# Causal mask moved from TensorE to VectorE, and exponentials transposed with 96 stationary columns

## The chip, the core and the metric

The kernel runs on one core of one Trainium2 chip. The metric is the device time of one execution in microseconds. TensorE (PE, its weight loads PEld), VectorE (DVE), ScalarE (ACT), GpSimd (POOL) and SyncE (SP) run their own instruction streams and meet at semaphores.

## What is computed

Images and tokens become 93 rows of 192 values in each of 32 sequences. Then comes one causal attention with 12 heads of 64, then a block with an ordinary attention (12 heads of 16) and a mixture of 8 experts with the best two chosen. The part that matters here:

```python
scores = jnp.einsum('bqhe,bkhe->bhqk', q, k) / math.sqrt(D_HEAD)
causal = jnp.tril(jnp.ones((s, s), dtype=bool))
scores = jnp.where(causal[None, None], scores, -jnp.inf)
pattern = jax.nn.softmax(scores, axis=-1)
z = jnp.einsum('bhqk,bkhe->bqhe', pattern, v)
# the second attention, without a mask
att = jax.nn.softmax(jnp.einsum('bhqd,bhkd->bhqk', q, k) * hd ** (-0.5), axis=-1)
```

## The kernel before

The program has stages: images and text (to about 135 us in the profile), both attentions with the routing (155 to 931 us), and the experts (from about 965 us). The change lies in the attention stage.

That stage works on *units*: four heads (UH) of one sequence, for the first attention (kind "a", causal) or the second (kind "b"). Each sequence has three units of each kind, 192 in all, 96 a and 96 b. `unit_at` puts one unit into each step, a and b in turn, b three sequences behind a; so at the start of the stage only a-units run and at its end only b-units. Sequences come in groups of four (G), eight groups. The 93 rows are padded to 96 (SL); S is 93.

A unit goes through the engines over four steps. Every engine runs the same step loop with its part written in a fixed order:

- **step t, TensorE**: first the transposes T of unit t-2 (line 1435), then the products with the values of unit t-3 (line 1452), then the *fills* of the step (`fills_of`: projections of the next group, output projections, turns of layer-norm rows, gate and rank; banks from a ring of four), and last `scores` of unit t. For an a-unit `scores` first writes the mask: two products of an identity and the mask in the fast FP32 format, 192 columns each (line 1415), into the two banks of `s_pair`, on which four products of 64 rows accumulate (line 1421). For a b-unit there are four products of 32 rows (line 1425). A product in FP32 is two instructions in the profile, a transpose and a mask product one.
- **step t+1, VectorE**: the negated row maxima of the four heads, from `s_pair` (line 1157), first in its step. **ScalarE**: first the copy of the transposed exponentials of the unit before (line 879), then four exponentials with the maxima as bias (line 886), from `s_pair` into `score`, a buffer for two units.
- **step t+2**: T, which reads 93 columns of each head's `score`, then ScalarE's copy into `eT`; **step t+3**: the products with the values, then VectorE's reciprocal (line 1179) and scaling (line 1182).

There is one `s_pair`. So the scores of unit k+1 wait for the exponentials of unit k (`exp_done`), and T of unit k waits for the same.

GpSimd builds the constants (lines 685 to 689 the mask and its copies) long before the stage; in the stage it raises variances to the power -1/2 and normalises rows. VectorE also evacuates projections and runs the two layer norms of each sequence and, once a group, the routing (lines 1084 to 1135).

Of the kernel before, what the change touches and what calls it, by code (L numbers as in the profile page):

```python
# [8 lines left out]
ALU = mybir.AluOpType  # L9
ACT = mybir.ActivationFunctionType  # L10
AX = mybir.AxisListType
# [29 lines left out]
SL = 96  # L41
# [33 lines left out]
def at_least(eng, sem, value):  # L75

    if not isinstance(value, int) or value > 0:
        eng.wait_ge(sem, value)
# [24 lines left out]

UNITS = {unit_at(t): t for t in range(STEPS) if unit_at(t)}
ORDER = {unit: k for k, unit in enumerate(UNITS)}


def seq_at(t, after):
# [40 lines left out]
def program(nc, t, out):  # L149
# [11 lines left out]
    with ctx:  # L161
        scope = [ctx]

        def sb(name, shape, dt=F32):
            return scope[0].enter_context(nc.sbuf_tensor(name, shape, dt))
# [4 lines left out]
        def psum(name, shape):  # L170
# [30 lines left out]
        g1col, b1col = sb("g1col", [HALF, 2]), sb("b1col", [HALF, 2])  # L201
        bo_row, pb_row = sb("bo_row", [SL, D]), sb("pb_row", [SL, D])
        gb_row = sb("gb_row", [SL, E])
        causal, causal_r, ident_r = sb("causal", [SL, 2, SL]), sb("causal_r", [SL, 2, SL]), sb("ident_r", [SL, SL])
        earlier = sb("earlier", [SL, SL])
        head_rows, parity = sb("head_rows", [HALF, HEADS // SIXES]), sb("parity", [HALF, 2])
        neg_half = sb("neg_half", [SL, G])
# [116 lines left out]
            f1_ready f1T_done f1T_ready merge_done blend_half merged sines_copied f2T_done f2T_ready feat_done gelu_done seg_chain text_ready  # L324
            text_stored0 text_stored1 attn_w_loaded attn_vec_ready qkv_w_loaded weights_split nT_hi
            h_loaded0 h_loaded1 h_loaded2 res_ready n1pb_ready
            fill_done fill_free0 fill_free1 fill_free2 fill_free3 score_done max_ready exp_done et_done et_out pv_done zinv_done z_out
            r_ready r_stored0 r_stored1 route gap_ready ex_ready  pos_ready rows_copied scattered0 scattered1 counts_done tables
            tables_ready tails_stored0 tails_stored1 spare_stored zero_rows_ready attn_end moe_ones
            xt_loaded0 xt_loaded1 xt_loaded2 xt_loaded3 xT_done xT_ready up_done0 up_done1 w1_copied0 w1_copied1 w2_copied hid_ready0 hid_ready1  # L330
# [292 lines left out]
        def _(pool):  # L623
            links = [0]

            def link(ins):

                links[0] += 1
                ins.then_inc(s["pool_chain"], 1)
                pool.wait_ge(s["pool_chain"], links[0])  # L630
# [36 lines left out]
            for whole, high, low in ((wq, wq_hi, wq_lo), (wk_, wk_hi, wk_lo), (wv, wv_hi, wv_lo)):  # L667
# [16 lines left out]
            link(pool.tensor_tensor(parity[:], parity[:], head_rows[:, 4:6], ALU.add))  # L684
            link(pool.memset(causal[:], 0.0))
            link(pool.affine_select(out=causal[:], in_=causal[:], compare_op=ALU.is_ge, fill=NEG, base=0,
                                    pattern=[[0, 2], [-1, SL]], channel_multiplier=1))
            link(pool.tensor_copy(causal_r[:].bitcast(F32R), causal[:]))
            link(pool.tensor_copy(ident_r[:].bitcast(F32R), ident[0:SL, 0:SL]))
            link(pool.memset(earlier[:], 1.0))  # L690
            link(pool.affine_select(out=earlier[:], in_=earlier[:], compare_op=ALU.is_gt, fill=0.0, base=0,
                                    pattern=[[1, SL]], channel_multiplier=-1))
# [23 lines left out]
            for par in range(2):  # L716
                pool.wait_ge(s[f"text_stored{par}"], 16 * (NT // 2))
            pool.wait_ge(s["img_stored"], 64)

            def normalise0(n, j):  # L720

# [73 lines left out]
        def _(act):  # L795
# [77 lines left out]
            def step(t):  # L873
                unit = unit_at(t - LAG_T)
                if unit:
                    k = ORDER[unit]
                    act.wait_ge(s["et_done"], k + 1)
                    at_least(act, s["pv_done"], k - 1)
                    act.copy(eT[0:S, k % 2, :], t_bank[0:S, 0:UH * SL]).then_inc(s["et_out"], 1)  # L879
                unit = unit_at(t - LAG_MAX)  # L880
                if unit:
                    k = ORDER[unit]
                    act.wait_ge(s["max_ready"], k + 1)
                    at_least(act, s["et_done"], k - 1)
                    for at in range(UH):
                        ins = act.activation(score[:, k % 2, at, 0:S], s_pair[0:SL, at // 2, at % 2 * SL:at % 2 * SL + S], ACT.Exp, bias=nmax[:, k % 2, at:at + 1])  # L886
                    ins.then_inc(s["exp_done"], 1)
                n, place = group_at(t, EX)
                if n is not None and place == 0:
                    act.wait_ge(s["gap_ready"], n + 1)  # L890
                    act.activation(rc["ex"][:], rc["gap"][:], ACT.Exp).then_inc(s["ex_ready"], 1)
                for label in fills_of(t):
                    what, n = label[0], label[1]
                    if what == "nT":
                        bank, free = filled(act, *label)
                        copy_nT(bank, n, label[2]).then_inc(s["nT_hi"], 1)
                    elif what == "q":
                        c = label[2]
                        bank, free = filled(act, *label)
                        act.activation(qT[:, n % 2, c, :], bank[:, 0:GT], ACT.Identity, bias=bq[:, c:c + 1], scale=DH1 ** -0.5).then_inc(free, 1)  # L900
                    elif what == "zT":
                        h = label[2]
                        bank, free = filled(act, *label)
                        act.copy(z1T[:, 3 * h:3 * h + 3, :].rearrange("p a b -> p (a b)"), bank[:, 0:3 * SL]).then_inc(free, 1)
                    elif what == "qk2":
                        bank, free = filled(act, *label)
                        parts = bank[0:HALF, 0:2 * SIXES * SL].rearrange("p (w c t) -> p w c t", w=2, c=SIXES)
                        for par in range(2):
                            act.mul(q2T[:, n % 2, par], parts[:, 0], parity[:, par:par + 1])
                        act.copy(k2T[:, n % 2], parts[:, 1]).then_inc(free, 1)  # L910
                    elif what == "yT":
                        affine_copy(*filled(act, *label), yT[:, n % 2], g1col, b1col)
                    elif what == "h2T":
                        g = n % G
                        affine_copy(*filled(act, *label), h2T[:, :, g * SL:(g + 1) * SL], g2col, b2col)
                    elif what == "v2":
                        bank, free = filled(act, *label)
                        act.copy(v2[:, n % 2, :, 0:DH2], bank[0:SL, 0:D].rearrange("p (h e) -> p h e", e=DH2)).then_inc(free, 1)
                    elif what == "z2T":
                        bank, free = filled(act, *label)  # L920
                        act.copy(z2T[:].rearrange("p a b -> p (a b)"), bank[0:HALF, 0:2 * SL]).then_inc(free, 1)
# [23 lines left out]
        def _(dve):  # L945
# [202 lines left out]
            def step(t):  # L1148
# [4 lines left out]
                if unit:  # L1153
                    k = ORDER[unit]
                    dve.wait_ge(s["score_done"], k + 1)
                    at_least(dve, s["exp_done"], k - 1)
                    dve.tensor_reduce(nmax[:, k % 2].rearrange("p (r j) -> p r j", r=2), s_pair[0:SL, :, 0:2 * SL].rearrange("p r (j t) -> p r j t", j=2)[:, :, :, 0:S],  # L1157
                                      AX.X, ALU.max, negate=True).then_inc(s["max_ready"], 1)

                q = seq_at(t, NORM1)  # L1160
                if q is not None:
# [144 lines left out]
        def _(pe):  # L1306
# [93 lines left out]
            def scores(unit):  # L1400

                kind, q, u = unit
                k = ORDER[unit]
                n, g = divmod(q, G)
                own, keys = slice(g * SL, (g + 1) * SL), slice(g * SL, g * SL + S)
                if kind == "a" and g == 0:
                    for c in range(2 * u, 2 * u + 2):
                        evacuated(pe, "q", n, c)
                        evacuated(pe, "k", n, c)
                if kind == "b" and u == 0:  # L1410
                    evacuated(pe, "qk2", q)
                at_least(pe, s["exp_done"], k)
                if kind == "a":
                    for r in range(2):
                        pe.matmul(s_pair[0:SL, r, 0:2 * SL], ident_r[:].bitcast(F32R), causal_r[:].bitcast(F32R).rearrange("p a b -> p (a b)"), start=True, stop=False)  # L1415
                for j in range(2):
                    for r in range(2):
                        to = s_pair[0:SL, r, j * SL:j * SL + S]
                        if kind == "a":
                            half = slice(64 * r, 64 * r + 64)  # L1420
                            ins = pe.matmul(to, qT[half, n % 2, 2 * u + j, own], kT[half, n % 2, 2 * u + j, keys], start=False, stop=j == 1)  # L1421
                        else:
                            c, two = divmod(2 * u + r, HEADS // (2 * SIXES))
                            strip = slice(32 * two, 32 * two + 32)
                            ins = pe.matmul(to, q2T[strip, q % 2, j, c, :], k2T[strip, q % 2, c, 0:S], start=True, stop=True)  # L1425
                ins.then_inc(s["score_done"], 1)

            def step(t):
                unit = unit_at(t - LAG_T)
                if unit:  # L1430
                    k = ORDER[unit]
                    pe.wait_ge(s["exp_done"], k + 1)
                    at_least(pe, s["et_out"], k)
                    for at in range(UH):
                        ins = pe.transpose(t_bank[0:S, at * SL:(at + 1) * SL], score[:, k % 2, at, 0:S], ident[0:SL, 0:SL])  # L1435
                    ins.then_inc(s["et_done"], 1)
                unit = unit_at(t - LAG_PV)
                if unit:
# [169 lines left out]
```

## Time and profile before

| | |
|---|---|
| median of 3 runs | 1298.9 us (1285.82 to 1321.89) |
| the profiled execution | 1292.6 us, span 1290.8 us |
| TensorE busy | 1136.8 us (88%), 9157 products |
| VectorE, ScalarE, GpSimd busy | 652.6, 552.3, 362.6 us |
| mean granted clock of TensorE | 0.89 |

The span is that from the first to the last instruction. Times are microseconds from the span's start unless marked ns; busy time is that of an engine's instructions, whose ends for products are modelled, so that starts are the surer measure. The granted clock of TensorE is given as a share of 2.4 GHz; 0.5 is its lower level.

### The profile page before, as it was taken

To read this page: it belongs to the slowest core of one execution; us is meant where nothing else is said; L and a number is where in the kernel's file an instruction comes from. 1 tells how busy PE (TensorE), PEld (TensorE's weight loads), DVE (VectorE), ACT (ScalarE), POOL (GpSimd) and SP (SyncE) were. 2 spreads that over 40 slices of the span, in tenths; PEclk is the share of its full clock that TensorE was granted. 3 is DMA by queue.
4 is the path that set the end of the run, shared out by engine and by line. 5 is a ranking of instruction groups with operands and counts; after the bars stand their busy time and mean duration, and the time that the engine had idled before them with its cause. 6 is when DMAs were issued, how large, how long until landed. Compare 5 with 4: busy or idle time off the path is not lost.

```text
span 1290.8 us, 26831 instructions
## 1 busy us (share of the span) xinstructions
PE 1136.8 (88%) x9157; PEld 1047.0 (81%) x9157; DVE 652.6 (51%) x1877; ACT 552.3 (43%) x1675; POOL 362.6 (28%) x448
## 2 busy tenths in 40 slices
PE   1777999999999999999999999998816899999990
PEld 1655989999899899898999988887616899999990
DVE  4187445454654655655555553333332355555554
ACT  0333245556565465555555554353302233333330
POOL 5460221131351252432342251132340112112120
PEclk9878899999999899999899986576556899999996
DMA  8402000000000000000000000000037511111138
GB/s 184 103 22 60 14 1 2 10 2 11 10 20 10 10 20 10 11 19 10 5 17 11 6 22 3 6 15 10 14 89 184 150 38 43 40 40 40 40 88 242
DMA packets 62970, 52.64 MB, mean 41 GB/s; under 512 B 29071, under 2 KB 57220, under 8 KB 62869
## 3 DMA queue, kind: packets, MB, share of 16 engines
q1 hardware_dynamic: 42003, 35.90, 10.9%
q0 software_dynamic: 11024, 12.83, 3.7%
q10 hardware_dynamic: 9842, 2.57, 1.1%
q8 instruction: 62, 1.02, 0.3%
q14 instruction: 39, 0.32, 0.1%
HBM read 32.69 MB, written 18.48 MB: 40 GB/s over the span
## 4 chain that ended last, share of the span: by engine, by line
PE 72%; DVE 8%; DMA 7%; issue 6%; ACT 2%; POOL 2%; ACTq 1%; DVEq 1%; SPq 0%; POOLq 0%
PE bank L1377 12%; PE s_pair L1558 9%; PE bank L1452 9%; PE bank L1435 7%; PE bank L1570 7%; PE bank L1488 5%; PE bank L1499 4%; PE s_pair L1421 4%; PE s_pair L1425 3%; DMA y_d<-y_row,xt 2%; PE s_pair L1415 2%; PE bank L1503 2%; POOL xs_d L778 2%; PE bank L1483 1%; DVE txt_h L1016 1%
## 5 line engine op out<-in xcount | busy, mean ns | idle before, releaser
L886 ACT ACTIVATE score<-s_pair,nmax 96x93 f32<-96x93 f32 x768 | 195.1, 338 | 51.5 <-DVE nmax L1157 51.5
L709 POOL TENSOR_TENSOR ln_rstd<-ln_var,neg_half 96x1 f32<-96x1 f32 (+2 forms) x72 | 49.0, 680 | 574.5 <-DVE ln_var L1204 399.5
L879 ACT COPY eT<-bank 93x384 f32<-93x384 f32 x192 | 91.3, 475 | 229.4 <-PE bank L1435 229.2
L1452 PE MATMUL bank<-v,eT 93*96 93x65 f32 (+1 forms) x1536 | 169.2, 250 | 1.5 <-DVE z L1182 1.0
L1157 DVE TENSOR_REDUCE nmax<-s_pair 96x4 f32<-96x372 f32 x192 | 103.3, 538 | 126.4 <-PE s_pair L1425 78.8
L1452 PEld LDWEIGHTS bank<-v,eT 93*96 93x96 f32 x1536 | 160.8, 179 | 4.1 <-issue 2.3
L1558 PE MATMUL s_pair<-xT,w_now 96*128 96x128 f32 (+1 forms) x1296 | 159.3, 280 | 3.2 <-DVE w_now L463 1.8
L1558 PEld LDWEIGHTS s_pair<-xT,w_now 96*128 96x128 f32 (+1 forms) x1296 | 157.3, 197 | 4.0 <-DVE xT L1267 4.0
L1435 PE MATMUL bank<-ident,score 96*93 96x96 f32 x768 | 117.7, 280 | 6.3 <-ACT score L886 6.3
L787 POOL DMA_INDIRECT y_d<-y_row,xt x54 | 51.7, 957 | 250.2 <-DVE y_row L1290 250.2
L937 ACT ACTIVATE hidT<-s_pair 128x384 f32<-128x384 f32 x108 | 52.7, 490 | 151.7 <-PE s_pair L1558 151.6
L1570 PE MATMUL bank<-w_now,hidT 128*128 128x192 f32 x648 | 116.9, 331 | 0.0
L1435 PEld LDWEIGHTS bank<-ident,score 96*93 96x93 f32 x768 | 85.5, 174 | 25.8 <-ACT score L886 8.6
L1570 PEld LDWEIGHTS bank<-w_now,hidT 128*128 128x128 f32 x648 | 106.1, 193 | 0.4
L1267 DVE TENSOR_SCALAR xT<-bank,g2col,b2col 96x128 f32<-96x128 f32 x108 | 39.1, 401 | 124.2 <-PE bank L1544 124.2
L778 POOL DMA_INDIRECT xs_d<-rows,posi x64 | 85.4, 1335 | 38.2 <-DVE posi L1135 23.0
L1488 PE MATMUL bank<-wo,z1T 128*96 128x192 f32 x384 | 75.2, 350 | 0.0
L1179 DVE RECIPROCAL zinv<-bank 96x4 f32<-96x4 f32 x192 | 33.9, 177 | 76.2 <-PE bank L1452 76.0
L463 ACT COPY w_now<-experts_w 97x768 f32 x54 | 44.9, 832 | 62.7 <-DMA experts_w<-in_L_ffn_b 48.1
L1488 PEld LDWEIGHTS bank<-wo,z1T 128*96 128x96 f32 x384 | 64.9, 176 | 1.4
L1425 PEld LDWEIGHTS s_pair<-k2T,q2T 32*96 32x96 f32 x768 | 44.5, 174 | 26.0 <-issue 22.6
L1425 PE MATMUL s_pair<-k2T,q2T 32*96 32x93 f32 x768 | 60.8, 280 | 5.2 <-ACT score L886 5.2
(243 smaller groups left out, 2153.9 us busy)
## 6 DMA issues: line engine op xcount, KB each, us to landing
experts_w<-in_L_ffn_w SPq DMA_DIRECT2D x16, 576.0 KB
xt<-xs_d SPq DMA_DIRECT2D x54, 97.0 KB, 1.9
r_d<-r_out SPq DMA_DIRECT2D x8, 279.0 KB
txt_d<-txt_h SPq DMA_DIRECT2D x22, 84.0 KB, 1.7
h_in<-txt_d SPq DMA_DIRECT2D x8, 231.0 KB
last_r<-r_d SPq DMA_DIRECT2D x3, 576.0 KB, 6.8
last_ya<-y_d SPq DMA_DIRECT2D x3, 576.0 KB, 8.4
last_yb<-y_d SPq DMA_DIRECT2D x3, 576.0 KB, 7.0
```

Of the source, the lines that this page charges most:

```text
L778: pool.indirect_dma_start(out=xs_d, out_offset=bass.IndirectOffsetOnAxis(ap=posi[0:S, n % 2, choice, g:g + 1], axis=0), in_=rows[0:S, n % ...
L879: act.copy(eT[0:S, k % 2, :], t_bank[0:S, 0:UH * SL]).then_inc(s["et_out"], 1)
L886: ins = act.activation(score[:, k % 2, at, 0:S], s_pair[0:SL, at // 2, at % 2 * SL:at % 2 * SL + S], ACT.Exp, bias=nmax[:, k % 2, at:at + 1])
L937: act.activation(hidT[:, p % 2, h * (FF // 2):(h + 1) * (FF // 2)], banks[2 + h][:, 0:FF // 2], ACT.Gelu).then_inc(s[f"hid_ready{h}"], 1)
L1157: dve.tensor_reduce(nmax[:, k % 2].rearrange("p (r j) -> p r j", r=2), s_pair[0:SL, :, 0:2 * SL].rearrange("p r (j t) -> p r j t", j=2)[:, ...
L1377: ins = pe.matmul(to, a.bitcast(F32R), b.bitcast(F32R), start=first and k == 0, stop=last and k == len(products) - 1)
L1425: ins = pe.matmul(to, q2T[strip, q % 2, j, c, :], k2T[strip, q % 2, c, 0:S], start=True, stop=True)
L1435: ins = pe.transpose(t_bank[0:S, at * SL:(at + 1) * SL], score[:, k % 2, at, 0:S], ident[0:SL, 0:SL])
L1452: ins = pe.matmul(z_bank[0:SL, h * w:(h + 1) * w], eT[0:S, k % 2, at * SL:(at + 1) * SL], v, start=True, stop=True)
L1488: ins = pe.matmul(bank[0:SL, 0:D], z1T[:, c, :], wo[:, c, :], start=c == 0, stop=c == PAIRS - 1)
L1558: ins = pe.matmul(banks[2 + h][:, j * 128:(j + 1) * 128], w1_now[0:HALF + c, p % 2, c, first:first + 128], xT[0:HALF + c, p % 2, c, :], st ...
L1570: ins = pe.matmul(banks[6 + par][:, 0:D], hidT[:, par, c * 128:(c + 1) * 128], w2_now[:, par, c * D:(c + 1) * D], start=c == 0, stop=c == ...
```

## The change

T reads all 96 columns of each head, so its stationary operand has 96 columns instead of 93 and 96 rows are written to its bank; the three columns of padding in `score` are zeroed once by GpSimd, and TensorE asks for that before the first T.

The mask products and their two constants go. For an a-unit VectorE adds the mask to the scores on their way from `s_pair` into the unit's half of `score` (a mask for four heads), then takes the maxima from there, and ScalarE's exponentials read and write `score` in place. The scores that follow an a-unit wait for that addition (`masked`) instead of for the exponentials; those that follow a b-unit wait for the exponentials as before. The addition waits for T of the unit that held the same half of `score`.

```diff
+KINDS = [unit[0] for unit in UNITS]
+MASKED = [KINDS[:k].count("a") for k in range(len(KINDS))]
...
-        causal, causal_r, ident_r = sb("causal", [SL, 2, SL]), sb("causal_r", [SL, 2, SL]), sb("ident_r", [SL, SL])
+        causal = sb("causal", [SL, UH, SL])
...
-                                    pattern=[[0, 2], [-1, SL]], channel_multiplier=1))
-            link(pool.tensor_copy(causal_r[:].bitcast(F32R), causal[:]))
-            link(pool.tensor_copy(ident_r[:].bitcast(F32R), ident[0:SL, 0:SL]))
+                                    pattern=[[0, UH], [-1, SL]], channel_multiplier=1))
...
+            pool.memset(score[:, :, :, S:SL], 0.0).then_inc(s["score_pad"], 1)
...
-                        ins = act.activation(score[:, k % 2, at, 0:S], s_pair[0:SL, at // 2, at % 2 * SL:at % 2 * SL + S], ACT.Exp, bias=nmax[:, k % 2, at:at + 1])
+                        src = score[:, k % 2, at, 0:S] if unit[0] == "a" else s_pair[0:SL, at // 2, at % 2 * SL:at % 2 * SL + S]
+                        ins = act.activation(score[:, k % 2, at, 0:S], src, ACT.Exp, bias=nmax[:, k % 2, at:at + 1])
...
-                    dve.tensor_reduce(nmax[:, k % 2].rearrange("p (r j) -> p r j", r=2), s_pair[0:SL, :, 0:2 * SL].rearrange("p r (j t) -> p r j t", j=2)[:, :, :, 0:S],
-                                      AX.X, ALU.max, negate=True).then_inc(s["max_ready"], 1)
+                    heads = s_pair[0:SL, :, 0:2 * SL].rearrange("p r (j t) -> p r j t", j=2)[:, :, :, 0:S]
+                    if unit[0] == "a":
+                        at_least(dve, s["et_done"], k - 1)
+                        masked = score[:, k % 2].rearrange("p (r j) t -> p r j t", r=2)[:, :, :, 0:S]
+                        dve.tensor_tensor(masked, heads, causal[:].rearrange("p (r j) t -> p r j t", r=2)[:, :, :, 0:S], ALU.add).then_inc(s["masked"], 1)
+                        dve.wait_ge(s["masked"], MASKED[k] + 1)
+                        heads = masked
+                    dve.tensor_reduce(nmax[:, k % 2].rearrange("p (r j) -> p r j", r=2), heads, AX.X, ALU.max, negate=True).then_inc(s["max_ready"], 1)
...
-                at_least(pe, s["exp_done"], k)
-                if kind == "a":
-                    for r in range(2):
-                        pe.matmul(s_pair[0:SL, r, 0:2 * SL], ident_r[:].bitcast(F32R), causal_r[:].bitcast(F32R).rearrange("p a b -> p (a b)"), start=True, stop=False)
+                if k and KINDS[k - 1] == "a":
+                    pe.wait_ge(s["masked"], MASKED[k])
+                else:
+                    at_least(pe, s["exp_done"], k)
...
-                            ins = pe.matmul(to, qT[half, n % 2, 2 * u + j, own], kT[half, n % 2, 2 * u + j, keys], start=False, stop=j == 1)
+                            ins = pe.matmul(to, qT[half, n % 2, 2 * u + j, own], kT[half, n % 2, 2 * u + j, keys], start=True, stop=True)
...
+                    if k == 0:
+                        pe.wait_ge(s["score_pad"], 1)
                     pe.wait_ge(s["exp_done"], k + 1)
                     at_least(pe, s["et_out"], k)
                     for at in range(UH):
-                        ins = pe.transpose(t_bank[0:S, at * SL:(at + 1) * SL], score[:, k % 2, at, 0:S], ident[0:SL, 0:SL])
+                        ins = pe.transpose(t_bank[0:SL, at * SL:(at + 1) * SL], score[:, k % 2, at, :], ident[0:SL, 0:SL])
```

## Rows read from the trace of the kernel before

**Rows 1.** The page: busy time, share, instructions; granted clock in 40 slices, tenths.

```profile
PE 1136.8 (88%) x9157; PEld 1047.0 (81%) x9157; DVE 652.6 (51%) x1877; ACT 552.3 (43%) x1675; POOL 362.6 (28%) x448
...
PEclk9878899999999899999899986576556899999996
```

**Rows 2.** Stretches: length, busy us of PE, PEld, DVE, ACT, POOL; clock, DMA.

```profile
330.00:520.00 190.00, 186.83 (x1712) 169.57 (x1711) 106.55 (x355) 104.31 (x352) 67.83 (x86) 0.96 0.06 14
...
767.00:931.00 164.00, 152.02 (x1008) 134.43 (x1008) 60.89 (x233) 70.21 (x238) 42.02 (x57) 0.62 0.04 10
```

**Rows 3.** Waits of 160 to 930 us: waiter, releaser, us in total, times, longest.

```profile
PEld s_pair L1415 <- ACT score L886: 11.5, 22, 1.4
...
PE s_pair L1425 <- ACT score L886: 5.2, 9, 0.9
```

**Rows 4.** Timeline of PE around an a-unit's scores: start, length, what, count.

```profile
439.84 0.33 PE L1508 MATMUL bank<-ident,z 96*96 96x96 f32 x2
439.95 0.40 PE L1415 MATMUL s_pair<-causal_r,ident_r 96*96 96x192 f32 x2
440.28 0.58 PE L1421 MATMUL s_pair<-kT,qT 64*96 64x93 f32 x8
```

**Rows 5.** Timeline of PE around a b-unit's scores and T.

```profile
500.54 0.41 PE L1483 MATMUL bank<-ident,z 96*128 96x96 f32 x3
...
502.15 0.33 PE L1517 MATMUL bank<-ident,rows 96*96 96x96 f32 x2
...
502.40 0.58 PE L1425 MATMUL s_pair<-k2T,q2T 32*96 32x93 f32 x8
...
502.91 0.57 PE L1435 MATMUL bank<-ident,score 96*93 96x96 f32 x4
```

**Rows 6.** Loads of four lines of transposes: ns min/median/max, first and last start.

```profile
L1435 PEld LDWEIGHTS bank<-ident,score x768: 157/161/283, 158.3 to 926.5; 96*93 96x93 f32 x192
...
L1517 PEld LDWEIGHTS bank<-ident,rows x64: 125/129/279, 249.7 to 938.5; 96*96 96x96 f32 x64
...
L1348 PEld LDWEIGHTS bank<-ident,f x44: 160/163/288, 50.4 to 113.6; 112*97 112x97 f32 x44
...
L1356 PEld LDWEIGHTS bank<-ident,f x44: 180/185/329, 55.3 to 120.0; 112*121 112x121 f32 x44
```

**Rows 7.** Groups of VectorE: count, busy us, mean ns, idle before and its releaser.

```profile
L1157 DVE TENSOR_REDUCE nmax<-s_pair 96x4 f32<-96x372 f32 x192 | 103.3, 538 | 126.4 <-PE s_pair L1425 78.8 <-PE s_pair L1421 44.7
...
L1182 DVE TENSOR_TENSOR z<-bank,zinv 96x256 f32<-96x256 f32 x96 | 40.3, 420 | 3.3
```

**Rows 8.** Groups of ScalarE: copies from PSUM and from SBUF.

```profile
L918 ACT COPY v<-bank 96x192 f32<-96x192 f32 x32 | 10.9, 341 | 4.7 <-PE bank L1503 4.7
...
L847 ACT COPY f<-f1all 112x194 f32<-112x194 f32 x10 | 3.6, 358 | 3.1 <-DVE f L1008 3.1
```

**Rows 9.** Timeline of GpSimd before the attention stage, with the idle time before.

```profile
134.39 1.01 POOL L709 TENSOR_TENSOR ln_rstd<-ln_var,neg_half 96x4 f32<-96x4 f32 x1 [14.22 <-DVE ln_var L1031]
```

**Rows 10.** Timeline at a group boundary.

```profile
517.33 1.01 ACT L886 ACTIVATE score<-s_pair,nmax 96x93 f32<-96x93 f32 x4 [0.73 <-DVE nmax L1157]
...
518.48 0.58 PE L1425 MATMUL s_pair<-k2T,q2T 32*96 32x93 f32 x8 [0.64 <-ACT score L886]
```

**Rows 11.** Timelines of ScalarE and PE at the start of the stage.

```profile
169.60 1.01 ACT L886 ACTIVATE score<-s_pair,nmax 96x93 f32<-96x93 f32 x4 [2.18 <-DVE nmax L1157]
...
170.66 0.57 PE L1435 MATMUL bank<-ident,score 96*93 96x96 f32 x4
```

**Rows 12.** The chain that ended last, at the same boundary: start, length, what.

```profile
520.45 0.53 DVE nmax L1157
...
522.07 0.42 PE s_pair L1415 x2
522.49 0.51 PE s_pair L1421 x8
```

**Rows 13.** One stretch at the lower clock, as in rows 2.

```profile
426.40:436.40 10.00, 9.50 (x53) 8.69 (x52) 3.83 (x16) 4.18 (x16) 1.03 (x1) 0.50 0.07 23
```

More of the change, by code:

```diff
@@ L326, in program @@
             h_loaded0 h_loaded1 h_loaded2 res_ready n1pb_ready
-            fill_done fill_free0 fill_free1 fill_free2 fill_free3 score_done max_ready exp_done et_done et_out pv_done zinv_done z_out
+            fill_done fill_free0 fill_free1 fill_free2 fill_free3 score_pad score_done masked max_ready exp_done et_done et_out pv_done zinv_done z_out
             r_ready r_stored0 r_stored1 route gap_ready ex_ready  pos_ready rows_copied scattered0 scattered1 counts_done tables
```

## Prediction

> **What bounds the kernel now.** I read the page first, its busy times and its slices; then the stretches of the attention stage; then who waits for whom on TensorE; then the timeline around one unit of scores, the loads of the stationary operand, and the places where TensorE does wait.
>
> The page shows TensorE busy for 88% of the span, and in its slices the granted clock near full until slice 24, lower after it [rows 1]. The attention stage lies between 155 us and 931 us. In its middle TensorE is busy 186.83 of 190 us while VectorE works 106.55 us and ScalarE 104.31 us; in the last group, from 767 us, there are no projections left to fill the steps, and the mean clock is 0.62 [rows 2]. So TensorE's own instructions set the pace until 767 us, and a chain of waits joins them after it. The waits that the change touches are small: the b-units' scores wait 5.2 us in all for ScalarE's exponentials, in 9 places, and the weight loads of the mask products wait 11.5 us in 22 places [rows 3]. What is taken out of TensorE's stream in the first 600 us is therefore worth its whole length, unless a new wait takes its place.
>
> **The mask products.** 32 sequences of 3 units make 96 a-units, each with two products of line 1415. The price of a pair is the detour that TensorE makes through it. At 439.84 two transposes of line 1508 start; such a transpose takes 0.08 (three of them 0.41, two 0.33 [rows 4, 5]), so the last one starts at 439.92, and the scores of the a-unit start at 440.28: 0.36 us later [rows 4]. Where a b-unit's scores follow two transposes without a mask, the last of these starts at 502.23 and the scores at 502.40: 0.17 to 0.18 [rows 5]. The step from the full array to a part of its rows is paid in both. The difference is 0.18 us, 96 of them 17.3 us. I bound it by 0.15 (the rounding of these starts) and by 0.33, the distance from the first mask product to the scores [rows 4], that is 14 to 32 us; I take 17.3, since the second row is the very stream that will be left.
>
> **The transposes of the exponentials (T, line 1435).** There are 768, four a unit, and their first operand has 93 columns. Their steady pitch is 0.08, as that of transposes with 96 and 128 columns, so 96 columns change nothing there. But the four together take 0.57, where 0.41 for three and 0.08 for a fourth would make 0.49 to 0.50 [rows 5]: 0.07 to 0.08 is lost at the first, whose load can't run ahead because the scores before it used other rows of the array. The loads show why this may shrink: 93 columns take 161 ns (median at full clock), 97 columns 163, 121 columns 185, but 96 columns 129 [rows 6]. 96 is loaded faster than its neighbours on both sides. If the first load is exposed in full, 161 - 129 = 32 ns, say 0.035, comes off each of 192 units: 6.7 us. The bounds are nothing (if the loss is the change of rows alone) and the whole 0.07: 13.4 us.
>
> By the Trainium skill ("TensorE: Matmul & The Clock Gate", sections "LDWEIGHTS" and "Weight-path perf modes") a load's time grows with its columns, and the fast weight load is for 128 weights that are not FP32; by that rule 96 columns would cost about 2.5 ns more each, an estimate of 1.9 us more over all, and not 6.7 less. The rows at 93, 96 and 97 columns do not agree with it.
>
> **The work that moves to VectorE and ScalarE.** Each a-unit gets an addition over 372 elements. No such row is there; the reduction over the same 372 takes 0.538 us and a two-operand operation over 256 takes 0.420 [rows 7], so I take 0.54, 0.6 with the wait behind it (bounds 0.42 and 0.75). 96 of them are 58 us, beside VectorE's 106.55 of 190 us [rows 2]: hidden in sum, and later only where something waits. The reduction then reads SBUF; I leave it at 0.54. The exponentials read SBUF too: a copy of 194 elements from SBUF takes 358 ns, one of 192 from PSUM 341 [rows 8]; 0 to 0.04 for each of four, which I take into the 0.6. GpSimd loses two casts and gets a longer mask and one memset; the memset falls in the 14.22 us for which it idles ahead of 134.39, the rest earlier, all before the first T at 158.3 [rows 6, 9]: nothing.
>
> **Where the later exponentials matter.** The next b-scores wait for the addition alone, so their 5.2 us of waits go [rows 3]. But T of the a-unit, behind those scores, still needs the exponentials. At 517.33 they start and end at 518.34; the b-scores start at 518.48 after a wait of 0.64, and T 0.51 later, as in [rows 5], at 518.99 [rows 10]. With 0.6 more the exponentials end at 518.94: T starts when it did. The wait moves from the scores to T, and I count nothing for it (bound: the 5.2 us). At the start of the stage only a-units run; there T starts at 170.66, 0.05 behind the end of its exponentials at 170.61 [rows 11], and six units between 155 and 182 us stand like that or nearly: 6 x 0.6 = 3.6 us lost. The others have more to spare (0.65 at 518.34).
>
> At five group boundaries (near 330, 422, 520, 609 and 703 us) VectorE is the bound for some 10 us, with routing and three layer norms queued. There the maxima of a b-unit come at 520.45, and the a-scores wait for them: mask at 522.07, scores at 522.49 [rows 12]. One more addition ahead of these maxima puts the scores at 522.07 + 0.6 = 522.67, 0.18 later than now, while the sums above credit this stretch with two masks and three T, 0.46. So 0.64 is given back, five times: 3.2 us.
>
> **The sum**: 17.3 + 6.7 - 3.6 - 3.2 = 17.2 us off the profiled execution's 1292.6 us gives 1275. That execution is 0.5% under the median of the three runs, 1298.9, which themselves lie 36 us apart; about 2% is what a measurement of this kernel can tell from no change.
>
> **The rivals.**
> 1. *More columns, longer loads.* From 97 to 121 columns the load grows by 22 ns [rows 6], 0.9 ns a column; three more would add 2.8 ns to 768 loads, 2.1 us. Against it stands the 96-column row. The time: 1292.6 - 17.3 + 2.1 + 6.8 = 1284. It is the Trainium skill's rule of above.
> 2. *All of T's loss goes and the clock stays up.* T gives 13.4, the waits of 5.2 are gained, and the three stretches at 1.2 GHz before 767 us (24 us in all, one of them 426.4 to 436.4 at clock 0.50 with TensorE busy 9.50 of 10 [rows 13]) don't come: half of 24 is 12. 1292.6 - 17.3 - 13.4 - 5.2 - 12 + 6.8 = 1251. For it: the whole 0.07 stands in the row; against it: T's load stays exposed for 129 ns, and VectorE's queue at the group boundaries, where TensorE waits, grows.
> 3. *The clock falls more often.* A boundary where TensorE waits longer falls to 1.2 GHz, as at 426.3. Four more such stretches of 10 us cost 5 each: 1275 + 20 = 1295.
> 4. *T waits in every a-unit* (slower). The place is T behind the b-scores, the price up to 0.6, in 96 units 58 us: 1275 + 54 = 1329. It decides once some 70 units have less than 0.6 to spare; now about a dozen have.
>
> **How the numbers follow.** The forecast has 0.45, rival 1 0.18, rival 2 0.2, rival 3 0.12, rival 4 0.05. Rival 1 and rival 3 lie within 2% of before (1267 to 1318), rival 4 beyond it, rival 2 under it; of the forecast's own spread of some 12 us about a quarter (0.11) lies under 1267. So faster by over 2%: 0.31, within 2%: 0.62, slower: 0.07 (rival 4, and what of rival 3 adds up). The range runs from rival 2's time to a little beyond rival 3's: 1250 to 1298, leaving rival 4 and the tails outside; the forecast's own range is 1263 to 1287.
>
> **What would show it.** The four T taking 0.53 to 0.54 where they take 0.57, with loads of about 128 ns; a-scores starting 0.18 behind the last fill, as b-scores do; the addition at 0.54 and the first exponential 0.3 to 0.6 later; waits of T for the exponentials where the b-scores waited. Wrong would make it: T's group unchanged (then rival 1), waits at most a-units (rival 4), or a count of 1.2 GHz stretches before 767 us other than three.

## The result and the profile after

| | before | after |
|---|---|---|
| median of 20 runs each | 1301.2 us (1283.7 to 1327.2) | 1308.7 us (1300.0 to 1336.9) |
| the profiled execution, span | 1292.6 us, 1290.8 us | 1303.5 us, 1301.6 us |
| TensorE, VectorE, ScalarE busy | 1136.8, 652.6, 552.3 us | 1139.0, 703.0, 573.3 us |
| mean granted clock | 0.89 | 0.867 |

The changed kernel takes 1.0109 times as long (95% interval 1.0079 to 1.0140): about 14 us more, where 17 less were predicted. The two profiled executions stand 10.9 us apart. All ratios here are formed without disturbed executions, so they are not quotients of the medians.

The page of after answers to [rows 1]; its second line is the granted clock in 40 slices of 32.5 us, counted from 0.

```profile
PE 1139.0 (88%) x8965; PEld 1039.8 (80%) x8965; DVE 703.0 (54%) x1973; ACT 573.3 (44%) x1675; POOL 363.4 (28%) x447
...
PEclk9878969999899699699899897566556999999996
```

192 products are gone (9157 to 8965), and yet TensorE is busy 2.2 us longer. VectorE has 96 instructions and 50.4 us more, ScalarE 21 us more. Up to slice 24, where [rows 1] show 8 and 9 nearly throughout, 6 now stands in slices 5, 13 and 16.

**Where the time came from.** Both executions are cut at the same places of the program: first product with the values, last projection, last product with the values, first expert product, end. The columns are those of [rows 2]. Before:

```profile
160.60:758.30 597.70, 591.88 (x5467) 540.13 (x5465) 326.31 (x1059) 330.98 (x1115) 189.73 (x241) 0.98 0.04 11
758.30:929.00 170.70, 158.92 (x1084) 140.88 (x1082) 66.02 (x248) 72.72 (x246) 42.08 (x56) 0.64 0.04 9
929.00:979.90 50.90, 8.32 (x37) 6.17 (x36) 13.93 (x61) 4.96 (x9) 18.82 (x18) 0.50 0.51 121
979.90:1290.80 310.90, 272.84 (x2050) 269.91 (x2048) 159.34 (x329) 95.70 (x160) 51.67 (x54) 0.93 0.31 84
```

After:

```profile
159.80:777.60 617.80, 605.82 (x5305) 545.95 (x5302) 369.19 (x1142) 349.67 (x1116) 190.46 (x241) 0.92 0.04 10
777.60:943.80 166.20, 154.12 (x1058) 136.00 (x1056) 72.30 (x261) 75.12 (x246) 42.11 (x56) 0.63 0.04 10
943.80:995.90 52.10, 8.26 (x36) 6.12 (x36) 13.96 (x61) 4.96 (x9) 18.79 (x18) 0.50 0.52 121
995.90:1301.60 305.70, 266.97 (x2050) 264.11 (x2048) 159.41 (x329) 95.58 (x160) 51.89 (x54) 0.95 0.31 85
```

The first stretch, in which TensorE sets the pace, grew by 20.1 us: it issues 162 products fewer and its mean clock fell from 0.98 to 0.92. The stretches behind it changed by -4.5, +1.2 and -5.2 us, the start by -0.8; the experts are not touched by the change. So the loss lies in the first stretch, and the clock is what differs there. It differs in every execution that the ratio rests on: over the span it is 0.859 to 0.876 in the 17 of after, and 0.878 to 0.895 in 32 of before taken beside later runs. Summed over the trace, TensorE stands at 1.2 GHz in that stretch for 99.0 us, where it stood for 23.9 us before. Five of the six stretches at 1.2 GHz are these, all with TensorE wholly busy:

```profile
338.50:348.50 10.00, 10.00 (x54) 9.30 (x54) 5.95 (x24) 4.98 (x16) 1.03 (x1) 0.50 0.10 29
430.60:454.30 23.70, 23.70 (x128) 21.75 (x126) 9.92 (x35) 10.33 (x34) 1.33 (x2) 0.50 0.05 14
529.60:553.30 23.70, 23.70 (x127) 21.68 (x125) 9.68 (x35) 10.20 (x33) 1.08 (x2) 0.50 0.05 13
628.60:638.70 10.10, 10.10 (x54) 9.40 (x54) 5.83 (x23) 4.82 (x16) 1.03 (x1) 0.50 0.01 2
720.80:730.80 10.00, 10.00 (x54) 9.30 (x54) 4.22 (x16) 4.59 (x16) 0.00 (x0) 0.50 0.01 2
```

The sixth (167.8 to 188.1) is in the ramp where only a-units run; T starts there at 166.83 after a wait of 1.59 us. The five lie behind the five group boundaries; before, the clock fell behind two of the five, for 10.2 us each.

**What happens at a boundary.** First the chain that ended last, of after, around the third boundary (start, length, what); it answers to [rows 12]:

```profile
519.15 1.99 PE bank L1498 x12
...
522.94 0.54 DVE nmax L1166
...
526.71 0.56 DVE score L1163
527.27 0.02 issue
527.29 0.55 DVE nmax L1166
...
528.14 0.89 ACT score L888 x3
529.03 0.04 issue
529.08 0.53 PE bank L1445 x4
...
533.95 0.81 PE bank L1445 x4
```

Then the timeline of the same place, which answers to [rows 10]:

```profile
524.58 0.58 PE L1429 MATMUL s_pair<-kT,qT 64*96 64x93 f32 x8
...
527.40 0.58 PE L1433 MATMUL s_pair<-k2T,q2T 32*96 32x93 f32 x8
...
527.86 1.16 ACT L888 ACTIVATE score<-score,nmax 96x93 f32<-96x93 f32 x4 [1.72 <-DVE nmax L1166]
...
529.08 0.53 PE L1445 MATMUL bank<-ident,score 96*96 96x96 f32 x4 [1.10 <-ACT score L888]
```

From 521 to 528 us VectorE works without a pause, mostly on layer norms and routing. The a-scores are done at 525.16, but their mask is added only at 526.71, the maxima follow at 527.29, the exponentials at 527.86. The b-scores no longer wait for them and start at 527.40, early as meant; then T stands 1.10 us and, 0.5 us after it starts, the clock is at 1.2 GHz until 553.3. The last row of the chain shows what that costs: the same four transposes take 0.81 instead of 0.53. Before, the b-scores waited 0.64 here [rows 10], and the a-scores waited a few us later.

The waits of TensorE for the exponentials, from 160 to 767 us, before and then after (waiter, releaser, us in all, times, longest):

```profile
PE s_pair L1425 <- ACT score L886: 2.7, 5, 0.6
PE s_pair L1415 <- ACT score L886: 2.3, 4, 0.6
PE bank L1435 <- ACT score L886: 0.9, 1, 0.9
```

```profile
PE bank L1445 <- ACT score L888: 7.8, 9, 1.6
PE s_pair L1429 <- ACT score L888: 2.1, 6, 0.4
```

The waits grew by 4.0 us in all (5.9 to 9.9), and the larger part of them has moved to T, in a few long pieces.

**The prices of the pieces.** One a-unit of after on TensorE, which answers to [rows 4]:

```profile
374.43 0.33 PE L1518 MATMUL bank<-ident,z 96*96 96x96 f32 x2
374.69 0.58 PE L1429 MATMUL s_pair<-kT,qT 64*96 64x93 f32 x8
375.20 0.54 PE L1445 MATMUL bank<-ident,score 96*96 96x96 f32 x4
```

The last fill starts at 374.51, the scores 0.18 later, where it was 0.36. T's four take 0.54 instead of 0.57 [rows 5], and their loads 127 ns instead of 161 [rows 6]:

```profile
L1445 PEld LDWEIGHTS bank<-ident,score x768: 122/127/290, 157.8 to 941.2; 96*96 96x96 f32 x192
```

The groups of VectorE and ScalarE (count, busy us, mean ns, idle before), which answer to [rows 7, 8]:

```profile
L1163 DVE TENSOR_TENSOR score<-s_pair,causal 96x372 f32<-96x372 f32 x96 | 52.0, 542 | 35.8 <-PE s_pair L1429 33.5 <-DVE rt_before L1109 0.4
L1166 DVE TENSOR_REDUCE nmax<-score 96x4 f32<-96x372 f32 x96 | 51.5, 536 | 3.3
```

```profile
L888 ACT ACTIVATE score<-score,nmax 96x93 f32<-96x93 f32 x384 | 111.7, 363 | 52.8 <-DVE nmax L1166 52.8
L888 ACT ACTIVATE score<-s_pair,nmax 96x93 f32<-96x93 f32 x384 | 98.1, 341 | 40.7 <-DVE nmax L1166 40.6
```

**The account of the first stretch.** The scores of 81 a-units and T of 155 units lie in it: 81 x 0.178 + 155 x 0.034 = 19.7 us less on TensorE (0.178 and 0.034 are medians from the starts, finer than the rounded rows: from the last fill to the scores 0.442 and 0.264, from the first T to the second 0.158 and 0.124). Waits: +4.0. 75.1 us more at 1.2 GHz: if everything took twice as long there, 37.5. By products it is somewhat less: 514 run in the 97.8 us of the six windows, 5.26 a us, the other 4791 in 520.0 us, 9.21 a us, so 43% of 75.1 is lost, 32 us (the mix of products is not the same in both). That gives +16 to +22 us; measured are +20.1. The Trainium skill ("TensorE: Matmul & The Clock Gate", section "HAM oscillation — how this bites in real kernels") prices time at the lower level at half its length; by that the account gives 21.8.

### The profile page after: what moved, and what is told of

The parts are those of the page before. It is cut to its first block, busy times and chain, and to the rows that moved or that the text cites. A ratio compares the mean times of both kernels' runs of the same rounds, so it can differ in the third digit from the quotient of the medians.

```text
span 1301.6 us, 26559 instructions
## 1 busy us (share of the span) xinstructions
PE 1139.0 (88%) x8965; PEld 1039.8 (80%) x8965; DVE 703.0 (54%) x1973; ACT 573.3 (44%) x1675; POOL 363.4 (28%) x447
## 4 chain that ended last, share of the span: by engine, by line
PE 67%; DVE 12%; DMA 6%; issue 6%; ACT 4%; POOL 2%; ACTq 1%; DVEq 1%; SPq 0%; POOLq 0%
PE bank L1385 11%; PE s_pair L1568 10%; PE bank L1462 8%; PE bank L1580 7%; PE bank L1445 6%; PE bank L1498 6%; PE bank L1509 4%; PE s_pair L1429 4%; ACT score L888 3%; PE s_pair L1433 3%; DMA y_d<-y_row,xt 2%; PE bank L1513 2%; DVE nmax L1166 2%; POOL xs_d L779 1%; PE bank L1493 1%
## 5 line engine op out<-in xcount | busy, mean ns | idle before, releaser
L1462 PE MATMUL bank<-v,eT 93*96 93x65 f32 (+1 forms) x1536 | 178.3, 258 | 1.9 <-DVE z L1190 1.3
L1462 PEld LDWEIGHTS bank<-v,eT 93*96 93x96 f32 x1536 | 169.6, 187 | 5.0 <-issue 3.3
L888 ACT ACTIVATE score<-score,nmax 96x93 f32<-96x93 f32 x384 | 111.7, 363 | 52.8 <-DVE nmax L1166 52.8
L1445 PE MATMUL bank<-ident,score 96*96 96x96 f32 x768 | 114.0, 277 | 15.5 <-ACT score L888 15.3
L888 ACT ACTIVATE score<-s_pair,nmax 96x93 f32<-96x93 f32 x384 | 98.1, 341 | 40.7 <-DVE nmax L1166 40.6
L1445 PEld LDWEIGHTS bank<-ident,score 96*96 96x96 f32 x768 | 73.0, 138 | 36.6 <-ACT score L888 18.0
L1166 DVE TENSOR_REDUCE nmax<-s_pair 96x4 f32<-96x372 f32 x96 | 51.5, 536 | 84.7 <-PE s_pair L1433 83.7
L1498 PE MATMUL bank<-wo,z1T 128*96 128x192 f32 x384 | 80.5, 367 | 0.0
L1163 DVE TENSOR_TENSOR score<-s_pair,causal 96x372 f32<-96x372 f32 x96 | 52.0, 542 | 35.8 <-PE s_pair L1429 33.5
L1429 PEld LDWEIGHTS s_pair<-kT,qT 64*96 64x96 f32 x768 | 45.9, 181 | 28.3 <-issue 14.3
```

Source lines behind the costliest of these rows:

```text
L888: ins = act.activation(score[:, k % 2, at, 0:S], src, ACT.Exp, bias=nmax[:, k % 2, at:at + 1])
L1445: ins = pe.transpose(t_bank[0:SL, at * SL:(at + 1) * SL], score[:, k % 2, at, :], ident[0:SL, 0:SL])
L1462: ins = pe.matmul(z_bank[0:SL, h * w:(h + 1) * w], eT[0:S, k % 2, at * SL:(at + 1) * SL], v, start=True, stop=True)
L1498: ins = pe.matmul(bank[0:SL, 0:D], z1T[:, c, :], wo[:, c, :], start=c == 0, stop=c == PAIRS - 1)
```

## The experiments

The theory after this reading: VectorE's queue at the boundaries takes the addition on, TensorE's wait there becomes one longer piece, and the clock falls behind each. The rivals: a stream without mask products is thinner and falls more easily whatever VectorE does; or one of the two parts of the change costs more on TensorE than its rows say. The edits below are shortened.

**One part each.** `t96_only` keeps the mask on TensorE and gives T its 96 columns; `mask_only` does the reverse.

```diff
-pe.transpose(t_bank[0:S, ...], score[:, k % 2, at, 0:S], ...)    # t96_only, on before
+pe.transpose(t_bank[0:SL, ...], score[:, k % 2, at, :], ...)
-pe.transpose(t_bank[0:SL, ...], score[:, k % 2, at, :], ...)     # mask_only, on after
+pe.transpose(t_bank[0:S, ...], score[:, k % 2, at, 0:S], ...)
```

> The mask stays with TensorE; only the transposes read 96 columns. Theory of the waits (what cost the time is TensorE waiting for the later exponentials of a-units, and its clock falling to 1.2 GHz behind each such wait): no wait is added here, so 192 units times 0.038 us come off, 7.3 us: ratio 0.994, about 1294 us, and about three stretches at 1.2 GHz (some 24 us) before 767 us, as in the kernel before. Theory of the thinner stream (the mask products were dense work that kept the clock up): the same here. Rival of the longer loads: 2 us more, ratio 1.002.

> The mask by VectorE, the transposes with 93 columns as before. Both theories of the clock: the waits and the stretches at 1.2 GHz of the changed kernel stay, and 7 us of its gain are missing: ratio 1.017, about 1316 us, first gap among four transposes back from 0.120 to 0.158 us. If the 96 columns were what brought the clock down: ratio under 1.0, with three stretches at 1.2 GHz.

`t96_only` took 0.9974 of before (0.9925 to 1.0024), and was measured once more:

> Only the 96 columns once more, in more rounds: 192 times 0.038 us, ratio 0.994; if the loads are hidden after all, 1.0.

The second time it took 0.9962 (0.9913 to 1.0010). Both ratios stand for 3 to 5 us under before and both intervals just hold 1: the sign is as predicted, but it is not separated from nothing. `mask_only` took 1.0169 (1.0089 to 1.0249). So the loss comes from the moved mask, and the 96 columns give some of it back (after stands at 1.0109; the intervals of the two overlap).

**The mask products back, the addition kept; the addition alone.** `after_dead_products` issues the two mask products of each a-unit again, and the scores overwrite them. `before_dead_add` leaves the mask on TensorE and lets VectorE add zeros to the a-scores, into a buffer that nobody reads, ahead of the maxima.

```diff
+if kind == "a":                                     # after_dead_products
+    for r in range(2):
+        pe.matmul(s_pair[0:SL, r, 0:2 * SL], ident_r, causal_r, start=True, stop=True)
+if unit[0] == "a":                                  # before_dead_add
+    dve.tensor_tensor(four(unused), four_of(s_pair), four(nought), ALU.add).then_inc(s["added"], 1)
+    dve.wait_ge(s["added"], MASKED[k] + 1)
```

> The changed kernel, and the two mask products still issued ahead of each a-unit's scores, which write over them. Theory of the waits: the transposes wait for the exponentials at the group boundaries as in the changed kernel (a gap of 1.2 to 1.3 us), the clock falls behind them at all five, and 96 times 0.18 = 17 us come on top: ratio 1.02 to 1.03. Theory of the thinner stream: with the dense work back the clock stays up as in the kernel before (24 us at 1.2 GHz before 767 us instead of 99), which gives back some 37 us for the 17: ratio 0.99 to 1.0.

> The kernel before, with an addition of 372 elements on VectorE ahead of the maxima of each a-unit, whose result nobody reads; mask and scores as before. Theory of the waits: 0.56 us later maxima make TensorE wait 1.5 us instead of 0.97 at the group boundaries, and the clock falls there in most groups: 60 to 100 us at 1.2 GHz before 767 us, 18 to 38 us more, ratio 1.015 to 1.03. Theory of the thinner stream: TensorE's stream is as dense as before, no more falls, only some 3 us of waits: ratio 1.002 to 1.005.

`after_dead_products` took 1.0304 (1.0225 to 1.0384). The first stretch as above:

```profile
161.10:808.60 647.50, 637.11 (x5468) 576.15 (x5465) 371.07 (x1141) 350.26 (x1116) 191.05 (x241) 0.90 0.04 10
```

With the products back the clock still falls behind all five boundaries (126 us at 1.2 GHz). So the dense products do not keep the clock up beside the addition, and the falls do not need a thinner stream. The products cost 29.7 us here against after (1.9% by the two ratios): 81 x 0.18 = 15 for themselves, and most of the rest for 27 us more at 1.2 GHz.

`before_dead_add` took 1.0271 (1.0169 to 1.0374): an addition that VectorE has room for, and whose result nobody reads, costs 35 us. Its first stretch, and its third boundary:

```profile
166.60:796.30 629.70, 617.63 (x5467) 561.55 (x5466) 371.62 (x1141) 337.53 (x1115) 190.79 (x241) 0.94 0.04 10
```

```profile
533.38 0.52 DVE L1163 TENSOR_TENSOR unused<-s_pair,nought 96x372 f32<-96x372 f32 x1
...
534.51 1.01 ACT L890 ACTIVATE score<-s_pair,nmax 96x93 f32<-96x93 f32 x4 [1.31 <-DVE nmax L1165]
...
535.67 0.58 PE L1433 MATMUL s_pair<-k2T,q2T 32*96 32x93 f32 x8 [1.22 <-ACT score L890]
```

The b-scores' wait of 0.64 [rows 10] has become 1.22, longer by the addition, and the clock falls behind all five boundaries (75 us at 1.2 GHz). A longer queue of VectorE at the boundaries is thus shown to be enough by itself, with TensorE's stream as dense as before.

**TensorE's saving alone.** `no_mask` is `t96_only` without the two mask products and with nothing in their place: the causal mask is left out of the computation.

```diff
-for r in range(2):
-    pe.matmul(s_pair[0:SL, r, 0:2 * SL], ident_r, causal_r, start=True, stop=False)
```

> TensorE's saving alone: the kernel before with 96 columns for the transposes and the two mask products left out, with nothing on VectorE in their place (the causal mask is left out of the computation). The sum of the prediction: 17.3 + 7.3 us off, ratio 0.981. Theory of VectorE's queue: the queue is as long as before while TensorE comes to it 0.46 us earlier, so the waits at the boundaries grow a little and some of it is given back in falls of the clock: 0.98 to 0.99. If TensorE's saving is itself what brings the clock down: 1.0 or more.

It took 0.9949 (0.9897 to 1.0001), short of the 0.98 to 0.99 that the theory of the queue expected: next to `t96_only_b` (0.9962) the removal of 17 us of products brings about 2 us (the intervals are 0.5% to either side, some 6 us). The clock takes about the rest. In the executions that the two ratios rest on, its mean is 0.865 to 0.876 without the mask products and 0.884 to 0.891 with them; by the medians, 0.874 and 0.887 of some 1290 us, that is an estimated 33 us more at 1.2 GHz, worth 14 to 17 us at the 43 to 50% of the account above. The first stretches, of `no_mask` (one of its longer executions) and of `t96_only_b`:

```profile
168.20:778.20 610.00, 603.13 (x5304) 544.89 (x5302) 324.08 (x1059) 334.22 (x1115) 190.57 (x241) 0.92 0.04 11
```

```profile
165.50:763.10 597.60, 590.83 (x5468) 538.26 (x5466) 324.63 (x1060) 331.40 (x1116) 189.84 (x241) 0.97 0.04 11
```

In the first the clock falls in the ramp and behind four of the five boundaries (99.7 us at 1.2 GHz), in the second behind two (30.7 us). One boundary of `no_mask`:

```profile
438.17 1.01 ACT L887 ACTIVATE score<-s_pair,nmax 96x93 f32<-96x93 f32 x4 [1.11 <-DVE nmax L1158]
...
439.33 0.58 PE L1423 MATMUL s_pair<-k2T,q2T 32*96 32x93 f32 x8 [1.02 <-ACT score L887]
...
442.92 0.95 PE L1419 MATMUL s_pair<-kT,qT 64*96 64x93 f32 x8 [0.51 <-ACT score L887]
```

VectorE's queue is as long as before, TensorE arrives at it earlier and waits 1.02 instead of 0.64; the clock is at 1.2 GHz from 442.0, and the a-scores of 442.92 run at it. So TensorE's time is not gained at a place where another queue sets the end, even without the addition: it becomes a longer wait, and the clock falls more often. This bears on the rival too, since a stream without mask products does lose clock by itself. Here that goes with longer waits (1.36 us between product starts at four boundaries, 1.01 in `t96_only_b`); no run has the thinner stream without them, so `no_mask` does not take the two apart.

**Clearing the boundary.** Three ways: T and the products with the values one step later each (`after_t_late`); the first layer norm of the group after next (VectorE's statistics, GpSimd's scaling, TensorE's turns) moved out of the steps in which VectorE also routes (`after_stats_late`, and `before_stats_late` as its control); both (`after_both`).

```diff
-LAG_MAX, LAG_T, LAG_PV = 1, 2, 3                    # t_late: score has three buffers,
+LAG_MAX, LAG_T, LAG_PV = 1, 3, 4                    # and what waited for T k - 1 waits for k - 2
-RES, STATS0, NORM0, TURN0 = 2, 6, 12, 20            # stats_late
+RES, STATS0, NORM0, TURN0 = 2, 13, 17, 22
```

> The changed kernel with each unit's transposes one step later, so that they never wait for its exponentials (three buffers of exponentials). Theory of VectorE's queue: at the group boundaries the wait moves on to the a-scores, which need the exponentials of a b-unit that stands behind the same queue (a gap of about 2 us), and the clock falls there as before; only the waits at the start of the stage go, some 13 us with their fall: ratio 1.00, 70 to 90 us at 1.2 GHz before 767 us. Rival (it is the transposes' own wait, so their place decides): no falls, ratio 0.98 to 0.985.

> The changed kernel with the first layer norm of the group after next (VectorE's statistics, GpSimd's scaling, TensorE's turns) moved out of the steps in which VectorE also routes: 0.58 us less ahead of the masked unit at the boundary, in two steps. Theory of VectorE's queue: the gap before the transposes shrinks from 1.34 to about 0.7 us, the clock falls at fewer boundaries (some 45 us at 1.2 GHz before 767 us): ratio 0.985 to 0.995. If the falls had another cause than this queue: as the changed kernel, 1.01.

> Both: transposes one step later and the layer norm out of the routing's steps. Theory of VectorE's queue: nothing waits over half a microsecond at the boundaries, 10 to 30 us at 1.2 GHz before 767 us: the 24 us saved on TensorE come through and some of the falls of the kernel before go too: ratio 0.975 to 0.985. Rival: no better than the better one of the two alone.

> The kernel before with the same move of the layer norm, as a control. Theory of VectorE's queue: its waits of 0.97 us at the boundaries go too, and with them most of its 24 us at 1.2 GHz: ratio 0.985 to 0.99; so the change would be worth about 1% more on top where the queue is short. If the move is worth nothing by itself: 1.0.

| | ratio to before | interval | at 1.2 GHz in the first stretch of the profiled execution |
|---|---|---|---|
| `after_t_late` | 0.9771 | 0.9587 to 0.9955 | 133 us |
| `after_stats_late` | 1.0055 | 1.0013 to 1.0097 | 95 us |
| `after_both` | 0.9678 | 0.9544 to 0.9813 | 37.5 us |
| `before_stats_late` | 0.9836 | 0.9691 to 0.9981 | 6.8 us |

`after_stats_late` missed its expectation (0.985 to 0.995, some 45 us at 1.2 GHz). T still starts 0.93 us after the last score product at the boundaries (1.34 in after), and the clock falls behind all five; its mean clock is that of after:

```profile
161.90:774.50 612.60, 602.33 (x5304) 543.68 (x5302) 366.24 (x1141) 349.74 (x1115) 191.13 (x241) 0.92 0.04 11
```

The same move on before removes nearly all of its falls (6.8 us against 23.9). So beside its control the change costs 2.2% here (1.0055 against 0.9836), where it was expected to be worth about 1% more: a shorter queue alone does not make it pay. `after_t_late` is unsettled: its four executions lie between 1264 and 1313 us, and the profiled one is the longest, with two stretches of 61 us at 1.2 GHz. In it the products with the values wait for a scaling (0.98 from product to product), a new place of the same kind. With both edits together, three of the stretches at 1.2 GHz are left, 37.5 us against the 10 to 30 expected; the ratio is better than the 0.975 to 0.985 expected. There too the products with the values wait at all five boundaries (0.99 to 1.01 from product to product), where nothing over half a microsecond was expected.

**The change itself, with the boundary cleared.** `t96_both` has both edits, T's 96 columns, and the mask on TensorE; `after_both_b` is `after_both` again beside it. They differ in nothing but the place of the mask.

> 96 columns, transposes one step later and the layer norm out of the routing's steps, but the mask on TensorE as before: what the move of the mask is worth where VectorE's queue is short is the distance to the next run. If the mask products cost 0.18 us each pair there too, 17 us more than that run: ratio 0.98 against its 0.967. If the whole gain comes from the shorter queue and the later transposes: the same as that run.

> The changed kernel with transposes one step later and the layer norm out of the routing's steps once more, beside the run with the mask on TensorE: ratio 0.96 to 0.975; 20 to 40 us at 1.2 GHz before 743 us.

`t96_both` took 0.9870 (0.9831 to 0.9909), `after_both_b` 0.9739 (0.9682 to 0.9796). The first stretches, one kernel each:

```profile
158.30:742.20 583.90, 577.98 (x5449) 526.99 (x5448) 322.61 (x1056) 329.09 (x1113) 190.58 (x241) 0.99 0.05 11
```

```profile
157.90:739.00 581.10, 573.72 (x5286) 518.12 (x5284) 361.15 (x1137) 347.59 (x1114) 191.49 (x241) 0.97 0.05 11
```

By the ratios the moved mask is worth 1.3%, 17 us (8 to 26 by the two intervals), with the addition in place. In the first stretch of these two executions it is only 2.8 us, since `after_both_b` still has 37.5 us at 1.2 GHz against 6.8: what its products save there goes to the clock again. Of the 22.9 us between the two spans 15.4 lie in the stretch of the last group (180.5 and 165.1 us, with some 31 us less at 1.2 GHz) and 3.8 in the experts, which neither edit touches. So the 17 us are no measure of the price of a mask product; why the last group is shorter was not taken apart.

`after_both_b` is the fastest kernel here, 2.6% under before and 3.7% under after, and half of the 2.6% comes without the moved mask (`t96_both`). Its interval overlaps those of `after_t_late` and `before_stats_late`.

## Why the prediction was wrong

1. *What bounds the kernel: TensorE's own instructions until 767 us.* True of the sums, wrong of the five boundaries, which the prediction itself had named as VectorE's. `no_mask` shows that the saving is not gained across them: 17 us of products out, about 2 us gained, the rest lost to the clock.
2. *The mask products, 0.18 us each.* Right as a detour: 0.18 from the last fill to the scores, in place of 0.36. As time of the whole it did not come: about 2 us in `no_mask`.
3. *T, 0.035 us a unit.* Right in size on its line: 0.54, loads of 127 ns, 0.034 a unit (the expectations say 0.038). As time of the whole it is 0.3 to 0.4%, 3 to 5 us, not separated from nothing. Rival 1 is refuted: 96 columns are loaded faster than 93. The Trainium skill's rule ("TensorE: Matmul & The Clock Gate", sections "LDWEIGHTS" and "Weight-path perf modes") does not hold for these transposes: 127 ns at 96 columns against 161 at 93.
4. *The addition, 0.54, and 0 to 0.04 for an exponential from SBUF.* Right in the durations: 542 ns, and 363 against 341 ns. The sum of 0.6 was too small: four exponentials from SBUF take 1.16 instead of 1.01 [rows 10], and from the start of the output projection to the end of the exponentials it is 9.11 us before (509.23 to 518.34) and 9.87 after (519.15 to 529.02): 0.76.
5. *The wait moves from the b-scores to T, "and I count nothing for it".* The move is right, the price is not. At a boundary T has no 0.6 to spare: it stands 1.10 us. The wait did not only move, it grew by 0.46 (1.10 for 0.64): counted from the output projection, the exponentials end 0.76 later and TensorE reaches T 0.29 earlier (8.83 for 9.12 us, the wait left out). The waits in sum grew by only 4.0 us, less than the 3.6 + 3.2 that were allowed.
6. *Five boundaries at 0.64, 3.2 us.* This is the step that failed. Only the length of the wait was counted, not what TensorE's clock does behind it. The profile of before had such falls behind two boundaries, and the prediction used one of them as the row for rival 3. Two things were off there: how many fall (all five and the ramp, 75 us more at 1.2 GHz, against four more of 10 us), and how long one lasts (10 to 24 us). At 32 to 37 us this term is larger than the whole saving of 19.7 in the stretch. Either half of the move brings the clock down alone: VectorE's addition (`before_dead_add`), and the missing products, with which TensorE comes to the queue earlier (`no_mask`). The count of five was off by one as well: before, the fifth boundary has no distance over 0.6 us between product starts.
7. *Rival 3 at 0.12 and 1295.* It was the right mechanism, priced at 20 us instead of 32 to 37, and given too small a chance: in the profiled execution of `before_dead_add` one more addition in the queue is enough for a fall behind all five boundaries. Rival 4, T waiting in every a-unit, did not come: T waits in 9 places before 767 us.

The prediction's list of signs held the one that decided, a count of stretches at 1.2 GHz other than three.

## What to carry to other kernels

Work taken off the busiest engine is gained only as far as the next place where another engine's queue sets the end; look up those places one by one and put the change into each, as the sums over a stage don't show them. A wait of TensorE is to be priced with the time at 1.2 GHz behind it: here waits that grew by 4 us went with 75 us more at the lower clock. When work is moved to an engine with room, look first at what stands in its queue at its fullest point. Spreading that alone was not enough here (`after_stats_late`), and giving the consumer a step more alone is unsettled (`after_t_late`); with both, the mask's move gained 1.3% (`after_both_b` over `t96_both`), and without either it cost 1.7% (`mask_only`).

## What the runs showed of the hardware

FP32 transposes with 96 stationary columns are loaded in 127 ns, with 93, 97 and 121 columns in 161, 163 and 185 [rows 6].

In after, a fall of the clock behind a boundary lasts 10 or 24 us with TensorE wholly busy; over all runs it lasts 3 to 27 us, in `after_t_late` twice 61. What decides between these was not tried. Nor does the length of the wait alone decide whether the clock falls: before, distances of 0.97 us between product starts brought a fall behind two of four boundaries, in `after_stats_late` 0.93 us behind all five. What TensorE did in the microseconds around them differs in the two, and no run took that apart.

The fall in the ramp was not tried by itself. It stands in the profiled executions of after (20.5 us) and, among others, of `no_mask`, which has no addition (34.1 us), and not in those of `before_dead_add` and `t96_only_b`, though T waits there as well (1.69 and 1.48 us between product starts).
